# Adding the input rows by accumulating DMA transfers in the last layer of a graph network

### What is the reference?

```python
for l in range(3):
    scores = leaky(si[:, :, None] + sj[:, None, :] + attn_b[l])     # si, sj: x @ attn_w halves
    attn = softmax(where(mask, scores, -inf))
    h = layernorm(x + attn @ x, g1[l], beta1[l])
    ff = gelu(h @ W1[l] + b1[l]) @ W2[l] + b2[l]
    x = layernorm(h + ff, g2[l], beta2[l])
out = _layernorm(input + x)
```

### Which lines change?

In the last layer GpSimd's shift of the rows writes y in place of X, after y's last store has landed. GpSimd then issues two transfers from DRAM, of two graphs each, that add the input rows to y. SyncE's loads of x_input are left for the unit before the last alone, which VectorE still adds. VectorE's statistics wait for the transfers.

```diff
--- before.py
+++ after.py
@@ -214,6 +214,7 @@
         last_scaled = sem("last_scaled")
         last_y_done = [sem("last_y_done_0"), sem("last_y_done_1")]
         res3_done = sem("res3_done")
+        input_added = sem("input_added")
         stats3_done = sem("stats3_done")
         moments3_done = sem("moments3_done")
         norm3_step = sem("norm3_step")
@@ -481,12 +482,7 @@
                     need(sp, x_late, 16 * j)
                     sp.dma_start(X[:, bass.ds(8 * GD + 2 * GD * j, 2 * GD)].rearrange("p (b d) -> p b d", b=2 * G),
                                  x[bass.ds(8 * G + 2 * G * j, 2 * G), :, :].rearrange("b i d -> i b d")).then_inc(x_late, 16)
-                if add or before_last:
-                    n = t - 1 - LAST
-                    if not (isinstance(n, int) and n == 0):
-                        hold(sp, res3_done, n)
-                    if not (isinstance(n, int) and n == 0):
-                        hold(sp, y_in, 16 * n)
+                if before_last:
                     sp.dma_start(by_graph(x_input),
                                  x[bass.ds(group(t - 1) * G, G), :, :].rearrange("b i d -> i b d")).then_inc(y_in, 16)
                 if before_last:
@@ -622,15 +618,25 @@
                     pool.tensor_scalar(y[:, b * D:(b + 1) * D], y[:, b * D:(b + 1) * D], scratch3[:, 1, b:b + 1],
                                        scratch3[:, 3, b:b + 1], ALU.mult, ALU.add).then_inc(y_done, 1)
 
-            def add_input(u):
+            def shift_into_y(u):
 
                 n = u - LAST
-                hold(pool, x_step, 2 * u + 3)
-                hold(pool, y_in, 16 * n + 16)
-
+                pool.wait_ge(piece_stored, 32 * 2 * PIECES * (L - 1))
                 if not (isinstance(n, int) and n == 0):
                     hold(pool, stored, 16 * n)
-                pool.tensor_tensor(y, xg(u), x_input, ALU.add).then_inc(res3_done, 1)
+                hold(pool, x_step, 2 * u + 2)
+                pool.tensor_tensor(by_graph(y), by_graph(xg(u)), rows4(beta2_rows, u), ALU.add).then_inc(x_step, 1)
+
+            def add_input(u):
+
+                n = u - LAST
+                if not (isinstance(n, int) and n == 0):
+                    hold(pool, input_added, 32 * n)
+                hold(pool, x_step, 2 * u + 3)
+                for i in range(2):
+                    pool.dma_start(by_graph(y)[:, i * G // 2:(i + 1) * G // 2, :],
+                                   x[bass.ds(group(u) * G + i * G // 2, G // 2), :, :].rearrange("b i d -> i b d"),
+                                   accum_op=ALU.add).then_inc(input_added, 16)
 
             def shift_last_input():
 
@@ -710,9 +716,11 @@
                     shift_last_input()
                 if close and update and not before_last:
                     scale_x(pool, t - 1)
-                    shift_x(pool, t - 1)
-                if add:
-                    add_input(t - 1)
+                    if add:
+                        shift_into_y(t - 1)
+                        add_input(t - 1)
+                    else:
+                        shift_x(pool, t - 1)
 
             def finish():
 
@@ -1011,7 +1019,7 @@
                 if part != 1:
                     need(dve, moments_done, G * n + first)
                 for b in range(G // 2 if part == 1 else 0, G // 2 if part == 0 else G):
-                    if b % (G // per_src) == 0:
+                    if src_done is not None and b % (G // per_src) == 0:
                         (hold if per_src == 1 else need)(dve, src_done, per_src * n + b // (G // per_src) + 1)
                     dve.bn_stats(stats[:, b, :], src(b)).then_inc(stats_done, 1)
 
@@ -1097,14 +1105,19 @@
 
                 n = u - LAST
                 dve.wait_ge(x_step, 2 * u + 3)
-                dve.wait_ge(y_in, 16 * n + 16)
+                dve.wait_ge(y_in, 16)
 
                 need(dve, stored, 16 * n)
                 dve.tensor_tensor(y, xg(u), x_input, ALU.add).then_inc(res3_done, 1)
 
             def statistics3(u, src=lambda b: y[:, b * D:(b + 1) * D], part=None):
                 n = u - LAST
-                statistics(n, 0, src, res3_done, 1, stats3, stats3_done, moments3_done, part)
+                if isinstance(u, int) and u >= U - 2:
+                    if part != 1:
+                        dve.wait_ge(res3_done, u - U + 3)
+                elif part != 1:
+                    hold(dve, input_added, 32 * n + 32)
+                statistics(n, 0, src, None, 1, stats3, stats3_done, moments3_done, part)
 
             def aggregate3(u):
                 aggregate(u - LAST, u - LAST, stats3, stats3_done, moments3, moments3_done, norm3_step)
```

More of the change, by code:

```diff
@@ L623, in normalise3 @@
                                        scratch3[:, 3, b:b + 1], ALU.mult, ALU.add).then_inc(y_done, 1)
+            def shift_into_y(u):
+                n = u - LAST
+                pool.wait_ge(piece_stored, 32 * 2 * PIECES * (L - 1))
+                if not (isinstance(n, int) and n == 0):
+                    hold(pool, stored, 16 * n)
+                hold(pool, x_step, 2 * u + 2)
+                pool.tensor_tensor(by_graph(y), by_graph(xg(u)), rows4(beta2_rows, u), ALU.add).then_inc(x_step, 1)
             def add_input(u):
                 n = u - LAST
+                if not (isinstance(n, int) and n == 0):
+                    hold(pool, input_added, 32 * n)
                 hold(pool, x_step, 2 * u + 3)
-                hold(pool, y_in, 16 * n + 16)
-                if not (isinstance(n, int) and n == 0):
-                    hold(pool, stored, 16 * n)
-                pool.tensor_tensor(y, xg(u), x_input, ALU.add).then_inc(res3_done, 1)
+                for i in range(2):
+                    pool.dma_start(by_graph(y)[:, i * G // 2:(i + 1) * G // 2, :],
+                                   x[bass.ds(group(u) * G + i * G // 2, G // 2), :, :].rearrange("b i d -> i b d"),
+                                   accum_op=ALU.add).then_inc(input_added, 16)
             def shift_last_input():
```

### Where does the old version spend its time?

The page is one execution under the profiler, slowest core; times in us unless marked ns, Lnnn a source line. Parts: engine busy times, 40 slices in busy tenths (PEclk is TensorE's granted clock), DMA queues, the critical chain, the costliest instruction groups (busy, mean ns, idle before and its releaser), DMA issues.

```text
span 1250.0 us, 27384 instructions
## 1 busy us (share of the span) xinstructions
PE 1189.7 (95%) x7697; PEld 1071.7 (86%) x7697; DVE 1067.4 (85%) x2970; ACT 1074.8 (86%) x1918; POOL 807.0 (65%) x657
## 2 busy tenths in 40 slices
PE   1789999999999999999999999999999999999994
PEld 1579998998999898899989989998998898888984
DVE  6988988888898879888888888888899999999655
ACT  3659999999999989999999999998999888988861
POOL 6546777777645534654565455354588878887986
PEclk9889999999999999999999999999999999999997
DMA  6446333223222253222232222243333333333221
GB/s 213 142 123 212 126 127 119 85 92 106 65 68 71 91 161 136 91 95 86 85 101 68 70 74 61 68 154 108 96 103 109 100 112 101 107 101 114 100 86 51
DMA packets 120016, 130.72 MB, mean 105 GB/s; under 512 B 13928, under 2 KB 98188, under 8 KB 119948
## 3 DMA queue, kind: packets, MB, share of 16 engines
q1 hardware_dynamic: 118204, 127.55, 32.4%
q10 hardware_dynamic: 1744, 2.36, 0.6%
HBM read 83.51 MB, written 46.37 MB: 104 GB/s over the span
## 4 chain that ended last, share of the span: by engine, by line
PE 68%; DMA 7%; POOL 7%; issue 6%; DVE 5%; ACT 3%; SPq 2%; POOLq 0%; DVEq 0%; ACTq 0%
PE ps_hid L1331 21%; PE ps_hid L1335 11%; PE ps_mlp L1352 11%; PE ps_mlp L1357 10%; PE ps_mlp L1353 10%; PE ps_mix L1262 4%; DMA blocked<-masks 3%; DMA sj_parts<-sj_blocks 3%; POOL w_raw L622 2%; POOL scratch L598 1%; SPq L415 1%; DVE dot_junk L906 1%; PE ps_scores L1284 1%; DVE neg_scores L961 1%; DVE stats L1016 1%
## 5 line engine op out<-in xcount | busy, mean ns | idle before, releaser
L1352 PE MATMUL ps_mlp<-w_hi,act_hi 128*128 128x256 f32 x1536 | 373.2, 283 | 0.0
L1353 PE MATMUL ps_mlp<-w_lo,act_hi 128*128 128x256 f32 x1536 | 368.9, 279 | 0.0
L1059 DVE TENSOR_TENSOR act_lo<-ps_hid,act_hi 128x512 fp32r<-128x512 f32 x384 | 262.4, 683 | 115.5 <-ACT act_hi L809 113.8
L806 ACT ACTIVATE ps_hid<-ps_hid,cols 128x512 f32<-128x512 f32 x384 | 253.8, 661 | 68.2 <-PE ps_hid L1335 42.8
L1353 PEld LDWEIGHTS ps_mlp<-w_lo,act_hi 128*128 128x128 f32 x1536 | 289.5, 188 | 2.2
L1352 PEld LDWEIGHTS ps_mlp<-w_hi,act_hi 128*128 128x128 f32 x1536 | 289.2, 188 | 2.1
L1331 PE MATMUL ps_hid<-ht_hi,w_hi 128*128 128x512 f32 x768 | 246.0, 402 | 9.5 <-DVE act_lo L1059 7.5
L320 POOL TENSOR_TENSOR X<-X,g_rows 128x1024 f32 (+1 forms) x46 | 115.8, 2516 | 215.6 <-ACT X L758 215.6
L1335 PE MATMUL ps_hid<-ht_lo,w_hi 128*128 128x512 f32 x768 | 243.8, 399 | 1.2 <-DVE ht_lo L1051 1.2
L1331 PE MATMUL ps_hid<-ht_hi,w_lo 128*128 128x512 f32 x768 | 243.4, 399 | 0.0
L809 ACT ACTIVATE act_hi<-ps_hid 128x512 fp32r<-128x512 f32 x384 | 229.7, 598 | 12.1
(11 more groups left out here) (86 smaller groups left out, 1904.9 us busy)
## 6 DMA issues: line engine op xcount, KB each, us to landing
z_parts<-res SPq DMA_DIRECT2D x47, 512.0 KB, 2.6
zt_raw<-z_parts SPq DMA_DIRECT2D x188, 128.0 KB, 3.0
sj_rows<-sj_parts SPq DMA_DIRECT2D x46, 256.0 KB, 5.3
blocked<-masks SPq DMA_DIRECT2D x32, 256.0 KB, 5.7
w_raw<-in_x_dram SPq DMA_DIRECT2D x15, 512.0 KB, 5.9
out_dram<-w_raw SPq DMA_DIRECT2D x15, 512.0 KB, 3.2
w_raw<-in_L_gnn_W_dram SPq DMA_DIRECT2D x4, 1024.0 KB, 10.5
X<-in_x_dram SPq DMA_DIRECT2D x4, 1024.0 KB, 7.0
```

What stands on the lines that cost most here:

```text
L806: act.activation(ps_hid[c % 3][:, :], ps_hid[c % 3][:, :], ACT.Gelu, bias=col(b1_cols, u, c)).then_inc(gelu_done, 1)
L1059: dve.tensor_tensor(act_lo[:, c, :], ps_hid[c % 3][:, :], act_hi[:, c, :].bitcast(F32), ALU.subtract).then_inc(act_lo_done, 1)
L1352: pe.matmul(dst, act_hi[:, c, tok], w2_hi[:, c, :], start=(c == 0), stop=False)
L1353: pe.matmul(dst, act_hi[:, c, tok], w2_lo[:, c, :], start=False, stop=False)
```

### How fast was the old version?

| what | value |
|---|---|
| time, median of 3 (lowest to highest) | 1250.31 us (1250.12 to 1251.18) |
| profiled execution: its time, its span | 1251.87 us, 1250.0 us |
| busy in the span: PE, DVE, ACT, POOL | 95%, 85%, 86%, 65% |
| busy from 1062 to 1088 us: PE, DVE, ACT, POOL | 25.46, 24.16, 23.20, 21.34 us |

### What did the forecast say?

The bound was a 25.27 us loop: masked scores, GpSimd's shift and normalisation, store of y, sj and mask loads. Adding 2.2 us traffic and 1.4 us last steps to 1250.3 gave about 1254 us, 1246 to 1266 in 8 of 10 cases.

### Did it help?

Run time went up by 7.4%.

The changed kernel takes 1343.51 us (1342.41 to 1343.93, 4 runs) against 1250.46 us before: ratio 1.0742, 95% interval 1.0723 to 1.0761, so 93 us slower. All of it arises in the last layer. From the second to the twelfth write of y the kernel before needs 248.9 us (920.64 to 1169.54) and the changed one 332.1 us (922.63 to 1254.74), 8.3 us more in each of 10 steps.

What follows compares the result with a forecast made beforehand.

Steps and rivals of the forecast that it cites:

- The step that failed: Last layer, GpSimd: it ends its step within about a microsecond of before, later rather than earlier, and idles 3.10 us afterwards.
- this half: GpSimd's part in steps with masks: two DMA issues replace its 2.39 us addition, after a later shift; no gain claimed.
- The issues' price: GpSimd's two DMA issues per step in the last layer: estimated at about 1.2 us each, without a trace row.
- The traffic term: Input rows travel beside the mask load and also read y: 0.2 us in each of some 11 steps, 2.2 us.
- The store's wait: GpSimd's shift now waits for the store of y, 3.3 us to land, and starts about a microsecond later.
- The last steps without masks: End of the last layer, chain through GpSimd itself: two such steps at 0.7 us add 1.4 us.

### Why was the prediction wrong?

The forecast was 1254 us, 1246 to 1266; the kernel takes 1343.5 us, 7.4% above the kernel before.

**The step that failed.** The forecast said that GpSimd ends its step within about a microsecond of before, so that in the steps with masks this half "costs and brings nothing". It counted GpSimd's time and left out when y is complete. In the program VectorE's statistics of y come a step after the addition; in time they follow it almost at once. VectorE takes the statistics of y ahead of the masked scores, in order, and these release GpSimd's next shift of the residual, normalisation and so the next transfers: y itself is in a loop. The old addition closed 1.45 us ahead of VectorE, and the mask gave 1.19 us more, so the slack was 2.6 us. From the end of GpSimd's scaling by g2 to a complete y the old kernel took 5.4 us (1017.27 to 1022.70), the new one 17.1 us (1054.22 to about 1071.3). Of the added 11.7 us, 1.3 us are the longer wait ahead of the shift, for the store of y, and 10.3 us the transfers in the addition's place. The added 11.7 us less the slack of 2.6 is 9.1 us a step, an estimate, on 25.1 (225.6 us for the nine steps between the writes of y at 920.64 and 1146.20): 34.2 us, and 33.8 us were measured.

**The main cause.** It is that delay of y, carried by VectorE's wait. With VectorE's statistics of y moved behind the masked scores and nothing else changed, the kernel took 1303.0 us, 40 us less; with four times the space for GpSimd's descriptors as well, 1279.9 us, 64 of the 93 us. With that space, moving the statistics brought 39.6 us too (1319.5 to 1279.9). Of what remained, the nine steps between the second and the eleventh write of y hold 20.3 us more than in the kernel before (245.9 against 225.6), and some 16 us of these lie in two steps in which the second issue still stalled and the steps right behind them.

**The issues' price was right, the stall was missed.** About 1.2 us was estimated for each, and 1.2 to 1.3 us was measured. But with 1024 bytes for descriptors the second issue of each of the 14 steps starts only after the first transfer has landed, 6.4 us without work in the step shown. With 4096 bytes that happens in 3 steps of 14, and the kernel takes 1319.5 us, 24 us less. The gain is that small because the second transfer then goes out beside the mask and sj loads and lands later: y came 2.7 us earlier in the step compared, not 6.4.

**The landing.** The forecast gave no time to it. In the changed kernel an accumulating transfer takes 6.5 to 8.2 us to land in the steps in which mask and sj loads are out beside it, and 4.0 to 4.5 us where they are not. Y is complete some 9.6 us after the first issue even where both follow at once. As plain copies, with the sum left out and the larger space, it is 8.5 us and the whole kernel 1299.1 us. So adding in the transfer, with its dearer issues (1.25 against 0.76 us) and two more stalls, accounts for about 20 us of the 66 that are left once the space is larger, and sending the rows on this path at that moment for most of the others.

**The traffic term.** The forecast added 0.2 us to each mask load. Its median went from 6.0 to 5.6 us in the changed kernel, and was 6.0 us in the kernel with more descriptor space and later statistics, in which the mask load was back in the loop: no cost to see. The contention runs the other way: the loads cost the accumulation some 3 us. In the last three steps of the changed kernel no mask and sj loads are left, and there the second issue starts 4.4 us after the first, and not 7.6:

```profile
1257.81 1.27 POOL L637 DMA_DIRECT2D w_raw<-in_x_dram  x1 [0.66 <-POOL w_raw L628]
1262.20 1.22 POOL L637 DMA_DIRECT2D w_raw<-in_x_dram  x1 [3.13 <-issue]
```

Those steps differ in more than these loads. But within the steps with masks, too, the second transfer, which goes out when the loads have landed, takes 4.0 to 4.5 us, and the first, beside them, 6.5 to 8.2. No run takes the loads away, so the 3 us are read from these rows.

**The store's wait.** The forecast had the shift a microsecond later for it. The trace shows 1.5 us of waiting, and the shift into y alone, with GpSimd's addition kept, costs some 2 us in all: about right, and small. Beside the transfers, where the slack is gone, its 1.3 us a step more stand in the chain.

**The last steps without masks.** 0.7 us was given to each of two. The two steps between the last three writes of y took 42.7 us before (1169.54 to 1212.19) and 50.1 us after (1254.74 to 1304.82), 3.7 us more each: the same latency, mis-sized. The forecast had also read the path of these steps wrongly. The chain of the kernel before runs mainly through GpSimd and ScalarE from 1114 to 1166 us, while the last mask load went out only at 1148.05, and from 1171 to 1232 us, in the last steps, through TensorE. In the changed kernel it is GpSimd's there, with the stalled issue in it. A piece of each chain, before and after (start us, us, what):

```profile
1171.32 1.20 PE ps_hid L1331 x4
```

```profile
1259.07 3.13 issue
```

**What stays open.** Space in which no accumulation stalls was not tried, so how much the last three stalls cost is read from step lengths. Why the stalls fall on each second transfer with 1024 bytes, and only on the 8th, 16th and 22nd with 4096, although never more than two are in flight, is open too. A second y buffer was not tried either.

### What carries over to other kernels?

When an operation moves from an engine to a DMA queue, compare the time at which its result is complete, not the engine's busy time, and look up how long after the old result its first reader came: here the slack was 2.6 us and the delay 11.7 us. An engine that waits in order hands such a delay to all behind it, so ask what its next instructions release. For transfers issued by GpSimd, look for time without work between two issues; if there is some, vary the descriptor space before blaming the transfer. And look which loads will be out at the moment at which the transfer goes: here they cost it 3 of some 7 us.

### What did the runs show of the hardware?

The second issue of a step can have to wait until the first transfer has landed, and how often depends on the descriptor space and on the kind of transfer: stalls in 14 of 14 steps with 1024 bytes, 3 with 4096; 5 and 1 for plain copies of the same bytes. With 272 packets a transfer against 80, accumulating appears to use the space up faster. The Trainium skill, page "DMA: Bandwidth & Descriptors", section "SWDGE vs HWDGE vs iDMA", says that GpSimd writes its descriptors into rings in a part of SBUF set aside, which the DMA engines drain. The runs agree in so far as the space alone changed the stalls.

The 256 KB accumulations took 4.0 to 4.5 us to land where no mask and sj loads were out, and 6.5 to 8.2 us beside these loads; plain copies of the same bytes took 3.0 to 3.3 us without them. The Trainium skill, page "DMA: Bandwidth & Descriptors", section "Anatomy of one DMA — SWDGE (gpsimd) path", gives a fit of 2.0 us plus bytes / 436e3 for one transfer of GpSimd's, an estimate of 2.6 us here. The undisturbed plain copy comes near it at 3.0 us; for the accumulation, and beside other loads, the measurement decides.

TensorE's granted clock fell with its idle time. From 1062 to 1088 us, by the windows of the changed kernel (length, then busy time and instructions of PE, PEld, DVE, ACT, POOL, then the granted clock, DMA share, GB/s):

```profile
1062.00:1088.00 26.00, 19.69 (x121) 18.28 (x121) 16.08 (x47) 15.71 (x30) 17.05 (x16) 0.80 0.27 68
```

It is 0.80, a mean over the two levels of 1.2 and 2.4 GHz, where the kernel before had 1.00 with TensorE busy for 25.46 us of the same stretch. The chain of the step shown has no TensorE work in it, so this followed the delay and did not make it.
